# A cross-attention and expert kernel: the attention's output from rounded halves, the logits from the experts' copy

## Chip, cores and metric

One Trainium2 chip, one core. The metric is the device time of one execution in microseconds; the kernel before took 445.48 us (median of three runs, 445.24 to 451.82).

## The reference

```
def _L0_xattn_ref(modality1, modality2, ...):
    x1 = layernorm(modality1, ln1_g, ln1_b)      # modality1 = layernorm(x)
    x2 = layernorm(modality2, ln2_g, ln2_b)      # modality2 = ctx_768
    q = x1 @ Wq + bq
    k = x2 @ Wk + bk
    v = x2 @ Wv + bv
    attn = softmax(einsum('bqe,bke->bqk', q, k) * E ** -0.5)
    return einsum('bqk,bke->bqe', attn, v) @ Wo + bo
x = x + _L0_xattn_ref(_layernorm(x), ctx_768, ...)
x = x + _L0_ffn_ref(_layernorm(x), ...)          # 8 routed experts, the best 2 of each row, and a shared one
```

x is 32 x 112 x 256, ctx_768 is 32 x 375 x 192, and all is float32. The second line of logits in `_L0_ffn_ref` is `xf @ gate_w.T + lb_bias`; its sigmoid ranks the experts for each row.

## The kernel before

The weights are folded once: `A` is Wq, Wk and both gains in one matrix, `VO` (97 x 2 x 256) is Wv times Wo with the biases as one more row. The last row of `VO` is loaded by a DMA of SyncE (semaphore `bo_full`). Each of the 32 sequences b is then one attention: the context is normalised (`X2N`, GpSimd L656), transposed (`X2T`), scored against the queries (`s_ps`), and the softmax's numerators `P` (ScalarE L1226) are transposed (`PT`) and multiplied with `X2N` to give `ct_ps` (L1510). ScalarE copies that to `CT` (L1255) and TensorE multiplies `CT` with `VO` into `o_ps` (L1526), two float32 matmuls of 256 columns. VectorE then scales `o_ps` by the inverse row sum and adds it to the row of x (L948, semaphore `xmid_ready`).

Everything is a software pipeline. Each engine runs `step(i)` for i from -5 to 43, in program order, and the engines meet only at semaphores. In step i the scores of sequence i+1, the transposed numerators of i, the context product of i-1 and the output of i-2 are made. The order of an engine's work within a step is written out by hand:

- TensorE: in even steps the transposes of `N1` of two sequences (L1450); scores of i+1 (L1459); transposes of the context i+2 (L1470); in even steps the queries (L1481); transposes of `SEND` (L1492); transposes of `P` (L1499); `ct_ps` of i-1 (L1510); in some odd steps the logits (L1430) and counts; `o_ps` of i-2 (L1526).
- ScalarE: `X1T` and `q_t` in even steps, `X2T` (L1204), two copies of the transposed normalised rows, one to `XNT` (L1216, all rows, read by the experts) and one to `XNS` (L1219, a ring of four sequences, read by the logits), the exponentials of i+1 (L1226), `N1` of i+4 (L1235), `SEND` of i-3 (L1243), in steps 0 to 7 the high halves of the experts' weights (L1248), and last `CT` of i-1 (L1255).
- VectorE: inverse row sum, the negative maximum of the scores of i+1 (L935), `NM` (L919), the copy `PT` of i (L942), the sum into x of i-2 (L948), then `norms(i)` (the statistics of context and rows, and `var_eps`, which GpSimd turns into `rstd`), then a part of the routing of a block of four sequences from step 10 on: scoring, ranking, routing and placing take turns over four steps, scoring and routing in even steps.
- GpSimd: `rstd` (L648), `ctx_norm` of i+3 (L656), the rows sent to the experts' regions (indirect DMAs, L631).

Semaphores around the change: `ct_done` (TensorE has made `ct_ps`), `ct_ready` (ScalarE has copied it), `o_done`, `xmid_ready`, `xnt_ready` (counted up by both copies of the transposed rows). After step 35 or so the plan of the experts' tiles, the tiles themselves and the shared expert follow; the shared and routed experts already work with rounded halves: a value is rounded to the matmul format float32r by a ScalarE copy, VectorE or GpSimd subtracts that from the value for the low half, and three matmuls (high x high, high x low, low x high) take the place of a float32 one (L1377, L1411, L1602, L1619).

Of the kernel before, what the change touches and what calls it, by code (L numbers as in the profile page):

```python
# [18 lines left out]
F32 = mybir.dt.float32  # L19
# [14 lines left out]
def attention_and_experts(nc, x, ctx_in, wq_t, wq, wk_t, wk, wv_t, wv, wo, g2_rows, columns, b2_columns,  # L34
# [44 lines left out]
    with top:  # L79
# [103 lines left out]
        CT = sb("context_t", [FH, 2, 2, T])  # L183
        XNS = sb("xn_t", [128, DT, BLOCK])
# [35 lines left out]
        WQT, _ = over("xn_t", "wq_t_sb", [128, DT, D])  # L220
        WKT, _ = over("xn_t", "wk_t_sb", [128, DT, DC], skip=4 * DT * D)
# [4 lines left out]
        WV, _ = over("x_norm", "wv_sb", [DC // 2, 2, D], skip=8 * D)  # L226

# [45 lines left out]
        PAST, end = over("xn_t", "past", [NT, NB, E])  # L273
        OH, end = over("xn_t", "one_hot", [NT, NB, E], skip=end - where["xn_t"])
        OFT, end = over("xn_t", "of_tile_parts", [NT, 4, NB, E], skip=end - where["xn_t"])
        DIAG, end = over("xn_t", "tiles_diagonal", [NT, 4, NT], skip=end - where["xn_t"])
# [89 lines left out]
        ct_ready = sem("ct_ready")  # L366
        o_done = sem("o_done")
# [322 lines left out]
        def _(dve):  # L690
# [232 lines left out]
            def step(i):  # L923
# [15 lines left out]
                if valid(i):  # L939
                    dve.wait_ge(pt_done, i + 1)  # L940
                    need(dve, ct_done, i - 1)
                    nc.vector.tensor_copy(PT[:, i % 2, :, :].rearrange("p a b -> p (a b)"), pt_ps[0:KP, 0:KT * T])\  # L942
                        .then_inc(pt_ready, 1)
                if valid(i - 2):
                    b = i - 2
                    dve.wait_ge(inv_ready, b + 1)
                    dve.wait_ge(o_done, b + 1)
                    nc.vector.scalar_tensor_tensor(out=X[:, b, :], in0=o_ps[0:T, 0:D],  # L948
                                                   scalar=RL[:, b % 4:b % 4 + 1], in1=X[:, b, :],
                                                   op0=ALU.mult, op1=ALU.add).then_inc(xmid_ready, 1)  # L950
# [210 lines left out]
        def _(act):  # L1161
            def halves(n):
                need(act, g_done, 2 * (n - 1))
                need(act, u_done, 2 * (n - 1))
                act.wait_ge(xnt_ready, 2 * GROUP * (n + 1))
                nc.scalar.activation(XSH[:, n % 2, :, :], XNT[:, :, n * BLOCK:(n + 1) * BLOCK], ACT.Copy)\
                    .then_inc(xhi_ready, 1)
# [19 lines left out]
            def step(i):  # L1187
# [24 lines left out]
                if valid(i - 4):  # L1212
                    b = i - 4
                    act.wait_ge(xnt_done, b + 1)
                    need(act, lg_done, (b - 4) // 2 + 1)
                    nc.scalar.activation(XNT[:, :, b * T:(b + 1) * T],  # L1216
                                         tr_ps[:, 0:2 * T].rearrange("p (a b) -> p a b", b=T), ACT.Copy)\
                        .then_inc(xnt_ready, 1)
                    nc.scalar.activation(XNS[:, :, (b % 4) * T:(b % 4 + 1) * T],  # L1219
# [25 lines left out]
                if 0 <= i < CHUNKS:  # L1245
# [4 lines left out]
                        .then_inc(whi_ready, 1)  # L1250
                if valid(i - 1):
# [75 lines left out]
        def _(pe):  # L1327
# [71 lines left out]
            def down(n):  # L1399
                if n == 0:  # L1400
                    pe.wait_ge(dlo_ready, 1)
                    pe.wait_ge(ct_ready, B)
# [14 lines left out]
            def logits(i):  # L1417
                if i in LOGITS_AT:
                    p = LOGITS_AT[i]
                    pe.wait_ge(xnt_ready, 2 * (2 * p + 2))  # L1420
# [6 lines left out]
                    for jj in range(2):  # L1427
                        b = 2 * p + jj
                        for kt in range(DT):
                            last = nc.tensor.matmul(logits_ps(p)[:, jj * E:(jj + 1) * E],  # L1430
                                                    XNS[:, kt, (b % 4) * T:(b % 4 + 1) * T], GW[:, kt, :],
# [12 lines left out]
            def step(i):  # L1444
                if i % 2 == 0 and valid(i + 2):
                    pe.wait_ge(n1_ready, i + 4)
                    need(pe, xnt_ready, 2 * (i - 4))
# [37 lines left out]
                if valid(i - 4):  # L1485
                    b = i - 4
                    pe.wait_ge(xn_ready, b + 1)
                    need(pe, xnt_ready, 2 * b)
# [13 lines left out]
                if valid(i - 1):  # L1502
                    b = i - 1
                    pe.wait_ge(pt_ready, b + 1)
                    need(pe, ct_ready, b)
# [8 lines left out]
                if valid(i - 2):  # L1514
                    b = i - 2
                    pe.wait_ge(ct_ready, b + 1)
# [6 lines left out]
                    if b == 0:  # L1523
                        pe.wait_ge(bo_full, 16)
                    for h in range(2):
                        last = nc.tensor.matmul(o_ps[0:T, 0:D], CT[:, b % 2, h, :], VO[:, h, :],  # L1526
                                                start=h == 0, stop=h == 1)
# [6 lines left out]
                if i == 38:  # L1534
                    pe.wait_ge(part_ready, 1)
                    pe.wait_ge(xnt_ready, 2 * B)
# [170 lines left out]
```

## Time and profile before

| | |
|---|---|
| median of 3 runs | 445.48 us (445.24 to 451.82) |
| the profiled execution's own time | 448.27 us |
| its span in the profile | 446.4 us |
| mean granted clock of TensorE | 0.949 |

The profile comes from one execution, and its durations are compared with that execution's own time. A row of the timeline gives the start, the duration, the engine and line, what is written from what, and in brackets how long the engine sat idle before it and what released it. Two instructions without a wait between them overlap at their edges, so the start of one to the start of the next is the time that an instruction holds its engine. float32 matmuls appear as more than one record each (x4 for the two matmuls of `o_ps`).

### The profile page before, as it was taken

What the parts mean: (1) busy time and instruction counts of PE and PEld (TensorE: products, weight loads), DVE (VectorE), ACT (ScalarE), POOL (GpSimd) and SP (SyncE); (2) the same over time, 40 slices, a digit from 0 to 9 for tenths busy, and PEclk for the clock granted to TensorE, in tenths of its full rate; (3) what the DMA queues carried; (4) which work ended last, traced back from release to release, by engine and by line L of the source; (5) the groups of instructions that cost most, each with busy time, mean ns of one, the idle gap of its engine ahead of it and who ended that gap; (6) DMA issues with size and microseconds to landing.
All of it is one profiled execution on the core that took longest, in us unless ns stands there. A gap on an engine that the chain in (4) does not pass through costs nothing.

```text
span 446.4 us, 9692 instructions
## 1 busy us (share of the span) xinstructions
PE 388.8 (87%) x2600; PEld 336.9 (75%) x2600; DVE 279.5 (63%) x1113; ACT 222.0 (50%) x528; POOL 244.4 (55%) x287
## 2 busy tenths in 40 slices
PE   8877999999999999999898957679897878987974
PEld 8756778887878777788688845669787878876974
DVE  1454666667777987886749964546444446665584
ACT  1145677666565656656338503325545455554330
POOL 1273777543677878978667471123464645665500
PEclk9688999999999999999969986999999999999996
DMA  8462547421133222213321131224455778785552
GB/s 208 133 157 97 169 134 195 148 66 39 58 92 90 86 78 81 90 33 93 107 64 53 56 92 33 72 57 146 131 156 155 198 217 232 194 285 166 155 167 82
DMA packets 34741, 54.33 MB, mean 122 GB/s; under 512 B 5726, under 2 KB 23777, under 8 KB 34562
## 3 DMA queue, kind: packets, MB, share of 16 engines
q1 hardware_dynamic: 27106, 38.21, 30.6%
q0 software_dynamic: 6096, 14.75, 9.7%
q10 hardware_dynamic: 1488, 0.75, 0.6%
q8 instruction: 24, 0.39, 0.4%
q14 instruction: 27, 0.22, 0.2%
HBM read 34.23 MB, written 20.38 MB: 122 GB/s over the span
## 4 chain that ended last, share of the span: by engine, by line
PE 60%; DVE 18%; issue 9%; ACT 4%; another core or an unknown queue 4%; DMA 1%; POOL 1%; DVEq 1%; SPq 1%; ACTq 0%; POOLq 0%
PE x2t_ps L1602 11%; PE s_ps L1459 7%; PE ct_ps L1510 6%; PE q_ps L1481 6%; PE x2t_ps L1470 4%; PE o_ps L1526 4%; PE s_ps L1619 2%; DVE x_sb L856 2%; PE tr_ps L1450 2%; PE ct_ps L1411 2%; PE x2t_ps L1377 2%; PE pt_ps L1619 2%; PE o_ps L1411 2%; PE pt_ps L1499 2%
## 5 line engine op out<-in xcount | busy, mean ns | idle before, releaser
L681 POOL DMA_INDIRECT expert_rows<-tile_out,row_to x63 | 64.6, 1025 | 63.4 <-ACT tile_out L1313 49.5
L631 POOL DMA_INDIRECT token_rows<-send,send_rows x64 | 63.4, 990 | 20.7 <-issue 15.4
L648 POOL TENSOR_TENSOR rstd<-var_eps,minus_half 128x5 f32<-128x5 f32 x39 | 47.1, 1207 | 42.8 <-DVE var_eps L735 42.4
L656 POOL TENSOR_SCALAR ctx_norm<-ctx_raw,rstd,minus_mean_rstd 125x192 f32<-125x192 f32 x96 | 46.9, 499 | 22.3 <-issue 13.7
L1459 PE MATMUL s_ps<-ctx_norm_t,q_t 97*112 97x375 f32 x128 | 46.8, 488 | 2.9 <-ACT probs L1226 1.9
L1602 PE MATMUL x2t_ps<-gate_up_hi,tile_t_hi 128*128 x126 | 38.6, 306 | 11.6 <-issue 9.9
L1204 ACT ACTIVATE ctx_norm_t<-x2t_ps 97x750 f32<-97x750 f32 x32 | 25.5, 796 | 40.5 <-PE x2t_ps L1470 39.1
L1510 PE MATMUL ct_ps<-probs_t,ctx_norm 125*97 125x112 f32 x384 | 42.7, 261 | 0.0
L1602 PE MATMUL x2t_ps<-gate_up_lo,tile_t_hi 128*128 x126 | 38.2, 303 | 2.2 <-issue 2.1
L1510 PEld LDWEIGHTS ct_ps<-probs_t,ctx_norm 125*97 125x97 f32 x384 | 39.8, 166 | 0.0
L1602 PE MATMUL x2t_ps<-gate_up_hi,tile_t_lo 128*128 x126 | 35.4, 281 | 0.0
L1602 PEld LDWEIGHTS x2t_ps<-gate_up_hi,tile_t_hi 128*128 128x128 f32 x126 | 23.7, 188 | 15.5 <-issue 15.4
L948 DVE SCALAR_TENSOR_TENSOR x_sb<-o_ps,row_sum_inv,x_sb 112x256 f32<-112x256 f32 x32 | 15.5, 483 | 30.8 <-PE o_ps L1526 27.9
L1526 PE MATMUL o_ps<-vo_sb,context_t 97*112 97x256 f32 x128 | 33.7, 386 | 0.0
L1470 PEld LDWEIGHTS x2t_ps<-identity,ctx_norm 125*97 125x97 f32 x192 | 25.1, 170 | 10.5 <-POOL ctx_norm L656 3.8
L1459 PEld LDWEIGHTS s_ps<-ctx_norm_t,q_t 97*112 97x112 f32 x128 | 21.4, 179 | 14.2 <-issue 4.5
L707 DVE BATCH_NORM_STATS2 stats<-ctx_raw 125x6 f32<-125x192 f32 x96 | 27.9, 347 | 4.5 <-DMA ctx_raw<-in_ctx_in 4.5
L1305 ACT ACTIVATE tile_silu<-x2t_ps 128x256 f32<-128x256 f32 (+1 forms) x32 | 12.5, 389 | 35.6 <-PE x2t_ps L1602 21.1
L1110 DVE TENSOR_TENSOR tile_hidden<-x2t_ps,tile_silu 128x256 f32<-128x256 f32 (+1 forms) x32 | 13.4, 417 | 25.5 <-ACT tile_silu L1305 21.8
L1481 PE MATMUL q_ps<-x_norm_t,a_sb 128*97 128x224 f32 x128 | 27.7, 360 | 0.0
L1235 ACT ACTIVATE x_norm<-x_sb,minus_mean_rstd,rstd 112x256 f32<-112x256 f32 x32 | 19.3, 602 | 16.5 <-DVE minus_mean_rstd L919 16.5
L1470 PE MATMUL x2t_ps<-identity,ctx_norm 125*97 125x125 f32 x192 | 27.3, 280 | 0.1
(260 smaller groups left out, 1095.3 us busy)
## 6 DMA issues: line engine op xcount, KB each, us to landing
ctx_raw<-in_ctx_in SPq DMA_DIRECT2D x32, 281.2 KB
tile<-token_rows SPq DMA_DIRECT2D x63, 129.0 KB
back<-expert_rows SPq DMA_DIRECT2D x16, 448.0 KB, 5.4
x_sb<-in_x SPq DMA_DIRECT2D x8, 448.0 KB, 6.5
out<-x_sb SPq DMA_DIRECT2D x7, 448.0 KB
stage<-in_gate_up_t SPq DMA_DIRECT2D x8, 320.0 KB, 3.6
token_rows<-send SPq DMA_DIRECT2D x8, 129.0 KB, 3.4
token_rows<-send,send_rows POOLq DMA_INDIRECT x64
```

The lines of the kernel that those rows point to most:

```text
L631: nc.gpsimd.indirect_dma_start(token_rows, bass.IndirectOffsetOnAxis(ap=SLOT[:, b, k:k + 1], axis=0), SEND[0:T, b % RING, :], None, bounds ...
L648: nc.gpsimd.tensor_tensor(RS[:, j, :], VE[:, j, :], HALF[:, :], ALU.pow).then_inc(rstd_ready, 1)
L656: nc.gpsimd.tensor_scalar(X2N[:, (i + 3) % 4, t, 0:DC], RAW[:, (i + 3) % 4, t, :], RS[0:KP, j, t:t + 1], NM[0:KP, j, t:t + 1], ALU.mult, A ...
L681: nc.gpsimd.indirect_dma_start(expert_rows, bass.IndirectOffsetOnAxis(ap=DEST[:, p % DESTS, k:k + 1], axis=0), YO[p % OUTS][:, k, :], None ...
L707: nc.vector.bn_stats(ST[0:KP, t, :], RAW[:, (i + 4) % 4, t, :]).then_inc(ctx_stats, 1)
L1204: nc.scalar.activation(X2T[:, i % 2, :, :], x2t_ps[0:FH, :, 0:K], ACT.Copy).then_inc(x2t_ready, 1)
L1459: last = nc.tensor.matmul(s_ps[0:T, 0:K], QT[:, (b // 2) % 2, h, (b % 2) * T:(b % 2 + 1) * T], X2T[:, b % 2, h, :], start=h == 0, stop=h == 1)
L1470: last = nc.tensor.transpose(x2t_ps[0:FH, h, t * KP:(t + 1) * KP], X2N[:, b % 4, t, h * FH:(h + 1) * FH], ID[0:KP, 0:KP])
L1481: last = nc.tensor.matmul(q_ps[0:FH, h * 2 * T:(h + 1) * 2 * T], A[:, kt, h * FH:(h + 1) * FH], X1T[:, kt, :], start=kt == 0, stop=kt == D ...
L1510: last = nc.tensor.matmul(ct_ps[0:FH, h * T:(h + 1) * T], X2N[:, b % 4, t, h * FH:(h + 1) * FH], PT[:, b % 2, t, :], start=t == 0, stop=t ...
L1526: last = nc.tensor.matmul(o_ps[0:T, 0:D], CT[:, b % 2, h, :], VO[:, h, :], start=h == 0, stop=h == 1)
L1602: last = nc.tensor.matmul(g_ps[:, p % 2, k * 256:(k + 1) * 256], v[:, p % 2, cols], w[:, bass.ds(at + kt * 2 * TILE, 2 * TILE)], start=n = ...
```

## The change

`CT` becomes the rounded high half of the context product (the same ScalarE copy, now written as float32r), and VectorE makes `CTL`, the low half, from `ct_ps` minus `CT`, in step i ahead of the sum into x of sequence i-2. It waits for `ct_ready` of sequence i-1. `VO` is split once in step 1: ScalarE rounds it (`VOH`, with the wait for `bo_full` there), VectorE subtracts (`VOL`). The output is made by six float32r matmuls in place of two float32 ones. TensorE's waits for `ct_ready` become waits for `ctl_ready`. The second copy of the transposed rows (`XNS`) is gone, the logits read `XNT`, `xnt_ready` counts once a sequence, and ScalarE no longer waits for `lg_done` there. The region of `XNS` keeps a place of 960 elements for the setup's weights, the plan, `VOH` and `CTL`.

```diff
-        CT = sb("context_t", [FH, 2, 2, T])
-        XNS = sb("xn_t", [128, DT, BLOCK])
+        CT = sb("context_t", [FH, 2, 2, T], F32R)
+        sb("setup_and_plan", [128, 960])
...
+        VOL, _ = over("vo_sb", "vo_lo", [FH, 2, D], F32R)
+        VOH, end = over("setup_and_plan", "vo_hi", [FH, 2, D], F32R)
+        CTL, end = over("setup_and_plan", "context_t_lo", [FH, 2, 2, T], F32R, end - where["setup_and_plan"])
...
 (VectorE, step)
                     nc.vector.tensor_copy(PT[:, i % 2, :, :].rearrange("p a b -> p (a b)"), pt_ps[0:KP, 0:KT * T])\
                         .then_inc(pt_ready, 1)
+                if i == 1:
+                    dve.wait_ge(voh_ready, 1)
+                    nc.vector.tensor_tensor(VOL[:, :, :], VO[:, :, :], VOH[:, :, :].bitcast(F32), ALU.subtract)\
+                        .then_inc(vol_ready, 1)
+                if valid(i - 1):
+                    b = i - 1
+                    dve.wait_ge(ct_ready, b + 1)
+                    nc.vector.tensor_tensor(CTL[:, b % 2, :, :].rearrange("p a b -> p (a b)"), ct_ps[0:FH, 0:2 * T],
+                                            CT[:, b % 2, :, :].rearrange("p a b -> p (a b)").bitcast(F32),
+                                            ALU.subtract).then_inc(ctl_ready, 1)
                 if valid(i - 2):
...
 (ScalarE, halves)
-                act.wait_ge(xnt_ready, 2 * GROUP * (n + 1))
+                act.wait_ge(xnt_ready, GROUP * (n + 1))
 (ScalarE, step)
                     act.wait_ge(xnt_done, b + 1)
-                    need(act, lg_done, (b - 4) // 2 + 1)
                     nc.scalar.activation(XNT[:, :, b * T:(b + 1) * T],
-                                         tr_ps[:, 0:2 * T].rearrange("p (a b) -> p a b", b=T), ACT.Copy)\
-                        .then_inc(xnt_ready, 1)
-                    nc.scalar.activation(XNS[:, :, (b % 4) * T:(b % 4 + 1) * T],
                                          tr_ps[:, 0:2 * T].rearrange("p (a b) -> p a b", b=T), ACT.Copy)\
                         .then_inc(xnt_ready, 1)
...
+                if i == 1:
+                    act.wait_ge(bo_full, 16)
+                    nc.scalar.activation(VOH[:, :, :], VO[:, :, :], ACT.Copy).then_inc(voh_ready, 1)
                 if valid(i - 1):
...
 (TensorE, down(0))
-                    pe.wait_ge(ct_ready, B)
+                    pe.wait_ge(ctl_ready, B)
 (TensorE, logits)
-                    pe.wait_ge(xnt_ready, 2 * (2 * p + 2))
+                    pe.wait_ge(xnt_ready, 2 * p + 2)
-                                                    XNS[:, kt, (b % 4) * T:(b % 4 + 1) * T], GW[:, kt, :],
+                                                    XNT[:, kt, b * T:(b + 1) * T], GW[:, kt, :],
 (TensorE, step)
-                    need(pe, ct_ready, b)
+                    need(pe, ctl_ready, b)
...
-                    pe.wait_ge(ct_ready, b + 1)
+                    pe.wait_ge(ctl_ready, b + 1)
...
                     if b == 0:
-                        pe.wait_ge(bo_full, 16)
+                        pe.wait_ge(vol_ready, 1)
+                    n = 0
                     for h in range(2):
-                        last = nc.tensor.matmul(o_ps[0:T, 0:D], CT[:, b % 2, h, :], VO[:, h, :],
-                                                start=h == 0, stop=h == 1)
+                        for c, w in ((CT, VOH), (CT, VOL), (CTL, VOH)):
+                            last = nc.tensor.matmul(o_ps[0:T, 0:D], c[:, b % 2, h, :], w[:, h, :],
+                                                    start=n == 0, stop=n == 5)
+                            n += 1
```

The other `xnt_ready` waits of TensorE are halved in the same way, and what lay over `xn_t` lies over `setup_and_plan`.

## Rows read from the trace of the kernel before

**Rows 1.** The page: busy time, share of the span, instructions of each engine
```profile
PE 388.8 (87%) x2600; PEld 336.9 (75%) x2600; DVE 279.5 (63%) x1113; ACT 222.0 (50%) x528; POOL 244.4 (55%) x287
```

**Rows 2.** Busy time of the engines in two stretches of 50 us
```profile
60.00:110.00 50.00, 48.89 (x339) 40.63 (x338) 33.71 (x153) 35.44 (x89) 28.92 (x39) 1.00 0.39 115
160.00:210.00 50.00, 48.38 (x346) 40.27 (x346) 38.38 (x185) 30.97 (x79) 40.07 (x51) 1.00 0.24 69
```

**Rows 3.** The timeline, starts of pairs of steps: TensorE's transposes of N1
```profile
54.94 0.60 PE L1450 MATMUL tr_ps<-identity,x_norm 112*128 112x112 f32 x4 [0.71 <-ACT x_norm L1235]
66.45 0.60 PE L1450 MATMUL tr_ps<-identity,x_norm 112*128 112x112 f32 x4 [0.50 <-ACT x_norm L1235]
...
89.65 0.55 PE L1450 MATMUL tr_ps<-identity,x_norm 112*128 112x112 f32 x4
```

**Rows 4.** The timeline, VectorE, ScalarE and TensorE around one odd step with routing
```profile
193.97 0.37 ACT L1219 ACTIVATE xn_t<-tr_ps 128x224 f32<-128x224 f32 x1
194.21 0.60 ACT L1226 ACTIVATE probs<-s_ps,minus_max 112x375 f32<-112x375 f32 x1
...
195.68 0.48 DVE L948 SCALAR_TENSOR_TENSOR x_sb<-o_ps,row_sum_inv,x_sb 112x256 f32<-112x256 f32 x1 [1.59 <-PE o_ps L1526]
195.86 0.37 ACT L1255 ACTIVATE context_t<-ct_ps 97x224 f32<-97x224 f32 x1
...
199.63 0.53 DVE L935 TENSOR_REDUCE minus_max<-s_ps 112x1 f32<-112x375 f32 x1
...
200.20 0.57 ACT L1226 ACTIVATE probs<-s_ps,minus_max 112x375 f32<-112x375 f32 x1 [1.41 <-DVE minus_max L935]
...
200.76 0.59 ACT L1235 ACTIVATE x_norm<-x_sb,minus_mean_rstd,rstd 112x256 f32<-112x256 f32 x1
...
200.91 0.48 DVE L948 SCALAR_TENSOR_TENSOR x_sb<-o_ps,row_sum_inv,x_sb 112x256 f32<-112x256 f32 x1 [0.26 <-PE o_ps L1526]
201.25 0.59 ACT L1243 ACTIVATE send<-x_sb,minus_mean_rstd,rstd 112x256 f32<-112x256 f32 x1
...
201.40 0.60 PE L1450 MATMUL tr_ps<-identity,x_norm 112*128 112x112 f32 x4 [0.61 <-ACT x_norm L1235]
201.75 0.34 ACT L1255 ACTIVATE context_t<-ct_ps 97x224 f32<-97x224 f32 x1
...
204.80 0.53 DVE L935 TENSOR_REDUCE minus_max<-s_ps 112x1 f32<-112x375 f32 x1
```

**Rows 5.** Groups by line and shape: VectorE's subtraction at 256 columns, product at 128
```profile
L1103 DVE TENSOR_TENSOR tile_hidden_t_lo<-tr_ps,tile_hidden_t_hi 128x256 fp32r<-128x256 f32 x16 | 6.7, 416 | 2.0 <-ACT tile_hidden_t_hi L1298 2.0
...
L1110 DVE TENSOR_TENSOR tile_hidden<-x2t_ps,tile_silu 128x128 f32<-128x128 f32 x1 | 0.3, 291 | 1.8 <-ACT tile_silu L1305 1.8
```

**Rows 6.** The timeline of one early step, with the weights' high half on ScalarE
```profile
61.62 0.48 DVE L948 SCALAR_TENSOR_TENSOR x_sb<-o_ps,row_sum_inv,x_sb 112x256 f32<-112x256 f32 x1 [1.59 <-PE o_ps L1526]
...
66.80 0.72 ACT L1248 ACTIVATE gate_up_hi<-stage 128x640 fp32r<-128x640 f32 x1
67.42 0.34 ACT L1255 ACTIVATE context_t<-ct_ps 97x224 f32<-97x224 f32 x1
```

**Rows 7.** TensorE's timeline: the output's float32 matmuls and what follows; two float32r ones
```profile
206.94 1.03 PE L1526 MATMUL o_ps<-vo_sb,context_t 97*112 97x256 f32 x4
...
207.80 1.43 PE L1459 MATMUL s_ps<-ctx_norm_t,q_t 97*112 97x375 f32 x4
...
245.73 0.28 PE L1411 MATMUL o_ps<-down_hi,hidden_hi 128*112 128x256 f32 x1
245.85 0.28 PE L1411 MATMUL o_ps<-down_lo,hidden_hi 128*112 128x256 f32 x1
```

**Rows 8.** The page: TensorE's granted clock in 40 slices of 11.16 us
```profile
PEclk9688999999999999999969986999999999999996
```

**Rows 9.** TensorE's timeline: scores at half and full clock, and the idle times ahead
```profile
31.72 0.61 PE L1450 MATMUL tr_ps<-identity,x_norm 112*128 112x112 f32 x4 [1.93 <-ACT x_norm L1235]
32.17 2.37 PE L1459 MATMUL s_ps<-ctx_norm_t,q_t 97*112 97x375 f32 x4
...
39.00 1.49 PE L1459 MATMUL s_ps<-ctx_norm_t,q_t 97*112 97x375 f32 x4 [1.25 <-ACT probs L1226]
```

More of the change, by code:

```diff
@@ L217, in attention_and_experts @@
         DESTF = sb("row_to_f", [128, 2, 2])
-        WQT, _ = over("xn_t", "wq_t_sb", [128, DT, D])
-        WKT, _ = over("xn_t", "wk_t_sb", [128, DT, DC], skip=4 * DT * D)
+        WQT, _ = over("setup_and_plan", "wq_t_sb", [128, DT, D])
+        WKT, _ = over("setup_and_plan", "wk_t_sb", [128, DT, DC], skip=4 * DT * D)
         WVT, _ = over("x_norm_t", "wv_t_sb", [128, DT, DC])
@@ L226, in attention_and_experts @@
         WV, _ = over("x_norm", "wv_sb", [DC // 2, 2, D], skip=8 * D)
+        VOL, _ = over("vo_sb", "vo_lo", [FH, 2, D], F32R)
+        VOH, end = over("setup_and_plan", "vo_hi", [FH, 2, D], F32R)
+        CTL, end = over("setup_and_plan", "context_t_lo", [FH, 2, 2, T], F32R, end - where["setup_and_plan"])
+        assert end <= where["send"]
         SG, _ = over("stage", "silu", [128, 2, BLOCK])
@@ L270, in attention_and_experts @@
         assert end <= where["send"] + 4 * RING * SW
[L273 to L276, printed above, removed]
+        PAST, end = over("setup_and_plan", "past", [NT, NB, E])
+        OH, end = over("setup_and_plan", "one_hot", [NT, NB, E], skip=end - where["setup_and_plan"])
+        OFT, end = over("setup_and_plan", "of_tile_parts", [NT, 4, NB, E], skip=end - where["setup_and_plan"])
+        DIAG, end = over("setup_and_plan", "tiles_diagonal", [NT, 4, NT], skip=end - where["setup_and_plan"])
         assert end <= where["send"]
@@ L366, in attention_and_experts @@
         ct_ready = sem("ct_ready")
+        ctl_ready = sem("ct_lo_ready")
+        voh_ready = sem("vo_hi_ready")
+        vol_ready = sem("vo_lo_ready")
         o_done = sem("o_done")
@@ L1446, in step @@
                     pe.wait_ge(n1_ready, i + 4)
-                    need(pe, xnt_ready, 2 * (i - 4))
+                    need(pe, xnt_ready, i - 4)
                     for kt in range(DT):
@@ L1487, in step @@
                     pe.wait_ge(xn_ready, b + 1)
-                    need(pe, xnt_ready, 2 * b)
+                    need(pe, xnt_ready, b)
                     if i % 2 == 0:
@@ L1535, in step @@
                     pe.wait_ge(part_ready, 1)
-                    pe.wait_ge(xnt_ready, 2 * B)
+                    pe.wait_ge(xnt_ready, B)
                     pe.wait_ge(lg_ready, B // 2)
```

## The prediction

> **What bounds the kernel now.** I read the page first: TensorE is busy 388.8 of 446.4 us, VectorE 279.5, ScalarE 222.0 [rows 1]. Then the stretches: TensorE is full both from 60 to 110 us and from 160 to 210, but VectorE's busy time rises from 33.7 to 38.4 of 50 as the routing begins [rows 2]. The page alone says "TensorE bound, so cheaper matmuls pay". The timeline says less. A pair of steps (one set of transposes of N1 to the next, call its start T) takes 11.51 us early (54.94 to 66.45), 11.60 for the two pairs after that, and (201.40 - 89.65) / 9 = 12.42 us once routing runs [rows 3, 4]. At 201.40 TensorE had been idle 0.61 us for `x_norm` [rows 4]: in odd steps the lists of VectorE and ScalarE, not TensorE, set when the next pair starts. The chain in that row group is what the reader should see: the sum into x (195.68), VectorE's statistics and scoring, the maximum (199.63), exponentials (200.20), `x_norm` (200.76), transposes (201.40). ScalarE goes on with `send` (201.25) and only then `context_t` (201.75 to 202.09). VectorE's next sum into x starts at 200.91, more than a microsecond before that copy ends, because today it needs nothing of it.
>
> **The output's matmuls.** Two float32 matmuls hold TensorE from 206.94 to 207.80, 0.86 us; float32r matmuls of the same 256 columns follow each other at 0.12 us [rows 7], so six cost 0.72. Gain 0.14 us a step, 4.5 us over 32 steps if TensorE set the pace in all of them. The contraction is 97 rows where the shown ones have 128, so from both sides: 0.72, and, if each of the six cost what one float32 matmul does, 6 x 0.43 = 2.6 us. I take 0.72, the row of the same format.
>
> **The copy taken off ScalarE.** L1219 holds ScalarE 0.24 us (193.97 to 194.21) [rows 4]. In odd steps it buys nothing: ScalarE sits idle 1.41 us before the exponentials, until the maximum comes [rows 4]. In even steps the exponentials follow it directly, and it brings `context_t` forward by 0.24.
>
> **The subtraction added to VectorE.** The nearest forms take 416 ns at 256 columns and 291 at 128 [rows 5], 0.98 ns a column, so 224 columns take 385 ns. With 0.04 us from an engine's end to the next engine's start (200.16 to 200.20 [rows 4]) and a small overlap with its successor, I put 0.35 us between the end of `context_t` and the start of the sum into x (0.3 to 0.43). On its own that is 11 us of VectorE's time, and it would fit in VectorE's idle time.
>
> **The wait added to VectorE** is the term that matters. It sits before the sum into x, and behind it on VectorE are queued that sum, all of `norms`, the logits' bias, the routing, and the next maximum. On the result wait GpSimd's `rstd`, ScalarE's exponentials and `x_norm`, and so TensorE's next pair. `context_t` is last in ScalarE's step, behind exponentials that wait for VectorE's maximum. That closes a loop round two engines, once per step: sum into x, VectorE's list, maximum, exponentials, `x_norm`, `send`, `context_t`, subtraction, sum into x. Its length with scoring: 3.95 (195.68 to 199.63) + 0.57 + 0.56 + 0.49 + 0.50 (to 201.75) + 0.34 + 0.35 = 6.76 us. With ranking: 3.89 (200.91 to 204.80) and the same 2.81 = 6.70 [rows 4]. The pair is 13.46 us; the other two steps of every four carry slightly lighter lists, so I take 13.3 on average, against 12.42. That is 0.88 more for each of the nine pairs from 89.65 to 201.40: **+7.9 us** (bounds: 0.5 a pair if some of the list slips in beside the wait, 1.05 at 13.46: 4.5 to 9.5).
>
> Before routing, in steps 1 to 7, ScalarE also makes the weights' high half ahead of `context_t`, which lengthens the loop although VectorE's list is short: 61.62 to 67.76 (67.42 + 0.34) and 0.35 is 6.49 a step, 12.98 a pair against 11.5 to 11.6 [rows 3, 6]. Two such pairs: **+2.9 us** (2 to 3.2). The pair between step 8 and step 10 has neither. There the even step decides: `context_t` would end at 196.23 - 0.24 = 195.99 on the clock of rows 4, and the sum into x would start at 196.34 instead of 195.68, 0.66 later. I take **+0.6**. Step 1 has the split of `VO`, a copy and a subtraction of 512 columns in front of the first `norms` that matter. From 0 (VectorE sits idle 1.59 us before its sum for TensorE [rows 6], which may take it) to 2.4 (two instructions of at most 0.8 each, the wait for the copy on top); I take **+1.0**. After step 28 the stretch without `x_norm` and the switch to the experts: the same wait in four steps, part of it covered by sends on GpSimd, 0 to 2, **+1.0**.
>
> The logits' other source, the renumbered counts and TensorE's new waits cost nothing: `CTL` of a sequence is made one VectorE step before TensorE needs it. Without that cover each would add the rest of VectorE's list to `ct_ps`. No DMA moves, and `bo_full` is long there in step 1.
>
> **TensorE's clock.** With the longer pair TensorE's idle time before the transposes of N1 grows from 0.61 to 0.61 + 0.88 + 2 x 0.14 = 1.8 us. The trace has the clock at 2.4 GHz through idle times up to 1.25 us (before 39.00), and at 1.2 GHz right after one of 1.93 us (before 31.72): the scores then took 2.37 us instead of 1.43 to 1.49 [rows 9]. From 45 us to 220 us the page shows no slow slice [rows 8]; afterwards 1.8 us per pair lies between the two cases, so some pairs should start at 1.2 GHz. One costs 0.9 us on the scores and as much again on what follows, of which part hides behind VectorE: 1.0 a fall, and three falls, **+3 us** (0 to 12). The Trainium skill (TensorE: Matmul & The Clock Gate, "What's actually happening") has the slow clock as the default that activity must lift, which speaks against this change: it buys matmul time and pays in idle time. Taken strictly it makes every pair of the longer loop start slow, the third case below.
>
> Sum: 7.9 + 2.9 + 0.6 + 1.0 + 1.0 + 3 = 16.4 us. The profiled execution took 448.27 us (span 446.4), which gives 464.7; its own time lies 2.8 us above the median of the runs, 445.48, so for a median I forecast **462.0 us**. TensorE's saved 4.5 us are not subtracted: they fall into its idle time.
>
> **The rivals.**
> 1. *The wait costs less than the loop says, 450 us, no change that can be told.* For it: even steps hold 1.59 us of VectorE's idle time [rows 4, 6], and there `context_t` (195.86) starts only 0.18 after the sum into x. If odd steps too found the copy ready within 0.4 us, pairs would pay 0.2 to 0.3 (11 of them, 3) and the early steps 2, with no fall of the clock: +5, 450.5 on the median's scale. Against it: the odd step's 202.09 against 200.91.
> 2. *The pace stays TensorE's, 441 us, faster.* The mechanism: six float32r matmuls free 4.5 us, and the subtraction runs wholly in VectorE's idle time. It needs `context_t` to end before VectorE is done with `PT`; from that point on the gain is kept, 445.5 - 4.5 = 441. In even steps it nearly holds, in odd ones ScalarE would have to be 1.2 us earlier, and taking 0.24 us off it does not do that.
> 3. *The clock falls in nearly every pair, 472 us.* Thirteen falls at 1.0 instead of three: +10 over the forecast. For it: 1.8 us is nearly the 1.93 before which it fell. Against: the trace has idle times up to 1.25 at full clock, and the work around them is dense.
>
> **How the numbers follow.** Forecast 0.63, rival 1 0.18, rival 2 0.04, rival 3 0.15. The forecast's own range, from the sums of the bounds that can occur together, is 454 to 469. The range that leaves out 2 in 10 reaches down to rival 1 and up to rival 3: 451 to 473. About 2%, 8.9 us (454.4), can be told from no change. Slower by over 2%: nearly all of the forecast (0.61) and rival 3, 0.76. Within 2%: 0.20. Faster: 0.04.
>
> **What would show it.** Right: in odd steps VectorE's subtraction starts 0.04 us after `context_t` ends and has an idle time of about 1 us before it, released by ScalarE; pairs of 13.3 us in the routed steps and 13.0 in the early ones; the output's six matmuls 0.12 us apart; TensorE idle 1.5 to 2 us before L1450; a few half-clock slices between 40 and 220 us. The forecast is wrong if pairs stay at 12.4 (rival 1 or 2), and its clock term is wrong if no slice or nearly all slices show a fall. If the output's matmuls are 0.2 us apart or more, the format's price was misread; the loop would hide it in odd steps.

## The result, and the profile after

The changed kernel takes 482.54 us (median of 10 runs, 465.33 to 487.3) against 446.56 us of the kernel before (10 runs, 445.24 to 452.16). It is slower. The ratio, 1.043 with the 95% interval [1.033, 1.053], comes from the two of the ten runs whose mean granted clock was 0.95 (465.33 and 467.6 us); the eight others, at 0.89 to 0.91, took 481 to 487 us and are 8% above before. The profiled execution of after took 489.47 us, its span is 487.6, its mean granted clock 0.89. The forecast was 462.0, its range 451 to 473: the direction is as forecast and two runs lie in the range, but the usual time lies above it.

The page of after, busy time and granted clock in 40 slices of 12.19 us (before: [rows 1, 8]), then its three groups that bear on the change (busy, mean ns, idle time before them and its releaser), and below them two groups of before:

```profile
PE 413.0 (85%) x2664; PEld 357.4 (73%) x2664; DVE 286.7 (59%) x1146; ACT 215.6 (44%) x497; POOL 244.4 (50%) x287
...
PEclk9689989987889878888798997688999999998896
...
L960 DVE TENSOR_TENSOR context_t_lo<-ct_ps,context_t 97x224 fp32r<-97x224 f32 x32 | 12.5, 392 | 47.0 <-ACT context_t L1273 47.0
...
L1241 ACT ACTIVATE probs<-s_ps,minus_max 112x375 f32<-112x375 f32 x32 | 18.5, 579 | 31.9 <-DVE minus_max L944 31.9
L1468 PE MATMUL tr_ps<-identity,x_norm 112*128 112x112 f32 x64 | 11.8, 318 | 23.9 <-ACT x_norm L1250 23.9
```

```profile
L948 DVE SCALAR_TENSOR_TENSOR x_sb<-o_ps,row_sum_inv,x_sb 112x256 f32<-112x256 f32 x32 | 15.5, 483 | 30.8 <-PE o_ps L1526 27.9 <-issue 2.5
...
L1226 ACT ACTIVATE probs<-s_ps,minus_max 112x375 f32<-112x375 f32 x32 | 18.6, 580 | 14.0 <-DVE minus_max L935 13.4
```

TensorE has cheaper matmuls and is yet busy 24 us longer: its granted clock is under nine tenths in all but one of the slices from 97 us to 244, where before had an unbroken row of nines from 45 to 223 [rows 8]. The subtraction costs 392 ns (385 was forecast), 12.5 us in all. VectorE is idle for 47.0 us before it, waiting for the copy. That is not all new: before, VectorE was idle for 30.8 us at nearly the same place, ahead of the sum into x and mostly for TensorE's `o_ps`. The exponentials wait 31.9 us for VectorE's maximum, against 13.4.

The timeline of after from one odd step into the next even one (start, duration, idle time before), to be laid beside [rows 4]:

```profile
135.93 0.39 DVE L960 TENSOR_TENSOR context_t_lo<-ct_ps,context_t 97x224 fp32r<-97x224 f32 x1 [1.94 <-ACT context_t L1273]
136.23 0.48 DVE L967 SCALAR_TENSOR_TENSOR x_sb<-o_ps,row_sum_inv,x_sb 112x256 f32<-112x256 f32 x1
...
140.18 0.53 DVE L944 TENSOR_REDUCE minus_max<-s_ps 112x1 f32<-112x375 f32 x1
...
140.75 0.57 ACT L1241 ACTIVATE probs<-s_ps,minus_max 112x375 f32<-112x375 f32 x1 [2.46 <-DVE minus_max L944]
141.31 0.59 ACT L1250 ACTIVATE x_norm<-x_sb,minus_mean_rstd,rstd 112x256 f32<-112x256 f32 x1
141.80 0.59 ACT L1258 ACTIVATE send<-x_sb,minus_mean_rstd,rstd 112x256 f32<-112x256 f32 x1
...
141.96 1.01 PE L1468 MATMUL tr_ps<-identity,x_norm 112*128 112x112 f32 x4 [1.58 <-ACT x_norm L1250]
142.30 0.34 ACT L1273 ACTIVATE context_t<-ct_ps 97x224 fp32r<-97x224 f32 x1
...
142.67 0.39 DVE L960 TENSOR_TENSOR context_t_lo<-ct_ps,context_t 97x224 fp32r<-97x224 f32 x1 [1.47 <-ACT context_t L1273]
142.76 2.71 PE L1477 MATMUL s_ps<-ctx_norm_t,q_t 97*112 97x375 f32 x4
142.98 0.47 DVE L967 SCALAR_TENSOR_TENSOR x_sb<-o_ps,row_sum_inv,x_sb 112x256 f32<-112x256 f32 x1
...
149.80 0.51 DVE L951 COPY probs_t<-pt_ps 125x336 f32<-125x336 f32 x1 [2.31 <-PE pt_ps L1517]
...
152.44 0.48 DVE L967 SCALAR_TENSOR_TENSOR x_sb<-o_ps,row_sum_inv,x_sb 112x256 f32<-112x256 f32 x1
```

Each link of the prediction's loop is there, and from one sum into x to the next it takes 142.98 - 136.23 = 6.75 us (6.76 was forecast). But TensorE had been idle 1.58 us before the transposes, its transposes take 1.01 us instead of 0.60 and its scores 2.71 instead of 1.43: half clock (the granted clock is 0.50 from 141.96 to 146.00). And then VectorE waits 2.31 us for TensorE before it can copy `probs_t`. From the start of the pair, 141.96, to the next sum into x it is 10.48 us; before it was 195.68 - 189.05 = 6.63 (the sum of [rows 4], the transposes of that pair in the trace of before at 189.05).

The starts of pairs and the scores of two of them, TensorE's timeline of after (before: [rows 3]):

```profile
43.68 0.60 PE L1468 MATMUL tr_ps<-identity,x_norm 112*128 112x112 f32 x4 [1.03 <-ACT x_norm L1250]
56.77 0.60 PE L1468 MATMUL tr_ps<-identity,x_norm 112*128 112x112 f32 x4 [1.97 <-ACT x_norm L1250]
57.21 1.43 PE L1477 MATMUL s_ps<-ctx_norm_t,q_t 97*112 97x375 f32 x4
...
69.83 0.76 PE L1468 MATMUL tr_ps<-identity,x_norm 112*128 112x112 f32 x4 [2.36 <-ACT x_norm L1250]
84.17 0.60 PE L1468 MATMUL tr_ps<-identity,x_norm 112*128 112x112 f32 x4 [1.17 <-ACT x_norm L1250]
96.52 0.60 PE L1468 MATMUL tr_ps<-identity,x_norm 112*128 112x112 f32 x4 [0.86 <-ACT x_norm L1250]
...
157.95 0.60 PE L1468 MATMUL tr_ps<-identity,x_norm 112*128 112x112 f32 x4 [0.98 <-ACT x_norm L1250]
158.39 2.21 PE L1477 MATMUL s_ps<-ctx_norm_t,q_t 97*112 97x375 f32 x4
...
234.75 1.01 PE L1468 MATMUL tr_ps<-identity,x_norm 112*128 112x112 f32 x4 [1.93 <-ACT x_norm L1250]
```

Early pairs take 13.09 and 13.06 us; the third, in which the clock falls, 14.34; the one without the weights' high half 12.35. The nine routed pairs take (234.75 - 96.52) / 9 = 15.36 us, against 12.42. Of the 41.2 us by which the span grew, 0.05 lie before 43.68, 6.8 between there and the first routed pair, 26.5 in the nine routed pairs, and 7.9 behind them.

The clock is not decided by the idle time right before the transposes alone. The pair at 56.77 began after 1.97 us of it, its scores took 1.43 us and its granted clock was 1.00 throughout; the one at 157.95 began after 0.98 us, its scores took 2.21 and its granted clock was 0.87. In the nine routed pairs starts after 0.86 to 0.99 us take turns with starts after 1.57 to 1.93, and the granted clock is 0.86 to 0.88 in the former pairs and 0.79 to 0.80 in the latter.

### The profile page after: what moved, and what is told of

Its sections match the earlier page's. It is cut to its first block, busy times and chain, and to the rows that moved or that the text cites. A ratio compares the mean times of both kernels' runs of the same rounds, so it can differ in the third digit from the quotient of the medians.

```text
span 487.6 us, 9794 instructions
## 1 busy us (share of the span) xinstructions
PE 413.0 (85%) x2664; PEld 357.4 (73%) x2664; DVE 286.7 (59%) x1146; ACT 215.6 (44%) x497; POOL 244.4 (50%) x287
## 4 chain that ended last, share of the span: by engine, by line
PE 44%; issue 17%; DVE 15%; ACT 8%; POOL 5%; another core or an unknown queue 2%; DVEq 1%; ACTq 0%; POOLq 0%
PE x2t_ps L1623 11%; PE s_ps L1477 6%; PE q_ps L1499 5%; PE x2t_ps L1488 3%; PE pt_ps L1640 2%; PE tr_ps L1468 2%; PE o_ps L1429 2%; PE ct_ps L1429 2%; PE s_ps L1640 2%; ACT x_norm L1250 2%; POOL rstd L657 2%; POOL token_rows L640 2%; ACT probs L1241 1%; DVE x_sb L865 1%
## 5 line engine op out<-in xcount | busy, mean ns | idle before, releaser
L1477 PE MATMUL s_ps<-ctx_norm_t,q_t 97*112 97x375 f32 x128 | 58.6, 591 | 2.5 <-ACT probs L1241 1.4
L1488 PEld LDWEIGHTS x2t_ps<-identity,ctx_norm 125*97 125x97 f32 x192 | 31.4, 212 | 15.2 <-issue 8.6
L1623 PE MATMUL x2t_ps<-gate_up_lo,tile_t_hi 128*128 x126 | 39.2, 311 | 3.6 <-issue 3.6
L960 DVE TENSOR_TENSOR context_t_lo<-ct_ps,context_t 97x224 fp32r<-97x224 f32 x32 | 12.5, 392 | 47.0 <-ACT context_t L1273 47.0
L1477 PEld LDWEIGHTS s_ps<-ctx_norm_t,q_t 97*112 97x112 f32 x128 | 24.3, 210 | 15.1 <-issue 8.8
L1488 PE MATMUL x2t_ps<-identity,ctx_norm 125*97 125x125 f32 x192 | 34.1, 327 | 0.5 <-POOL ctx_norm L665 0.5
L1623 PEld LDWEIGHTS x2t_ps<-gate_up_hi,tile_t_hi 128*128 128x128 f32 x126 | 24.2, 192 | 13.8 <-issue 13.4
L1499 PE MATMUL q_ps<-x_norm_t,a_sb 128*97 128x224 f32 x128 | 33.7, 416 | 0.0
L1241 ACT ACTIVATE probs<-s_ps,minus_max 112x375 f32<-112x375 f32 x32 | 18.5, 579 | 31.9 <-DVE minus_max L944 31.9
L1468 PE MATMUL tr_ps<-identity,x_norm 112*128 112x112 f32 x64 | 11.8, 318 | 23.9 <-ACT x_norm L1250 23.9
L1129 DVE TENSOR_TENSOR tile_hidden<-x2t_ps,tile_silu 128x256 f32<-128x256 f32 (+1 forms) x32 | 13.4, 417 | 28.0 <-ACT tile_silu L1323 24.4
L1499 PEld LDWEIGHTS q_ps<-x_norm_t,a_sb 128*97 128x97 f32 x128 | 26.1, 213 | 4.5
```

Source lines behind the costliest of these rows:

```text
L1241: nc.scalar.activation(P[:, (i + 1) % 2, :], s_ps[0:T, 0:K], ACT.Exp, bias=NMAX[:, (i + 1) % 4:(i + 1) % 4 + 1], accum_out=L[:, (i + 1) % ...
L1477: last = nc.tensor.matmul(s_ps[0:T, 0:K], QT[:, (b // 2) % 2, h, (b % 2) * T:(b % 2 + 1) * T], X2T[:, b % 2, h, :], start=h == 0, stop=h == 1)
L1488: last = nc.tensor.transpose(x2t_ps[0:FH, h, t * KP:(t + 1) * KP], X2N[:, b % 4, t, h * FH:(h + 1) * FH], ID[0:KP, 0:KP])
L1499: last = nc.tensor.matmul(q_ps[0:FH, h * 2 * T:(h + 1) * 2 * T], A[:, kt, h * FH:(h + 1) * FH], X1T[:, kt, :], start=kt == 0, stop=kt == D ...
L1623: last = nc.tensor.matmul(g_ps[:, p % 2, k * 256:(k + 1) * 256], v[:, p % 2, cols], w[:, bass.ds(at + kt * 2 * TILE, 2 * TILE)], start=n = ...
```

## The experiments

The expectations call the loop a ring. The ratios below are to the kernel before as it ran beside each kernel; its median was 452.75, 448.94 or 451.92 us there, so times are best compared by their ratios.

**The changed kernel once more**, unedited.

> The changed kernel once more, for a second trace of it. Theory 1 (the wait in VectorE's list closes a ring with ScalarE): pairs of routed steps are 13.2 to 13.5 us wherever the clock stays at 2.4 GHz. Theory 2 (the clock adds most of the time): the pairs of a run differ by the clock alone; those at half clock take 14.7 to 16 us, so a trace with few falls spans 464 to 467 us and one with falls in every pair 485 to 488.

It took 490.61 us at a mean clock of 0.895, with routed pairs of 14.7 to 16.0 us in the same order as the first profile's (15.09, 15.8, 15.07, 15.72, 15.08 at the end of both but for 0.01 here and there). The pattern of falls is not one execution's accident.

**Filled: the same kernel with more work for TensorE.** Its twelve steps 5, 7, ... 27 end in six matmuls that nobody reads:

```diff
+                    if i % 2 == 1 and 5 <= i <= 27:
+                        pe.wait_ge(xnt_ready, i - 3)
+                        pe.wait_ge(x1t_ready, (i + 1) // 2 + 1)
+                        for _ in range(6):
+                            nc.tensor.matmul(tr_ps[:, 0:128], ONES[:, :], ONES[:, :], start=True, stop=True)
```

> The changed kernel with six more matmuls of 112x128 by 128 columns (about 1.3 us, their output is never read) where TensorE idles at the end of each odd step from 5 to 27. Theory 2: the clock stays at 2.4 GHz from 45 to 220 us, pairs go to the ring's 13.2 to 13.5, every run lies at 462 to 467 us, where the changed kernel mostly takes 481 to 487: more work, 15 to 20 us less time. Rival (the long runs have another cause, as DMAs or GpSimd): the time stays at 481 to 487 or grows by the matmuls.

It took 467.57 us (464.91 to 468.96), ratio to before 1.028 [1.021, 1.036]: more work, and 15 us less than the median of the changed kernel, 23 less than the run above on the same chip. Two stretches, the nine routed pairs of after and then of the filled kernel (window, length, PE, PEld, DVE, ACT, POOL busy, granted clock, DMA share, GB/s):

```profile
97.00:235.00 138.00, 125.17 (x794) 103.48 (x793) 90.42 (x430) 66.06 (x161) 79.14 (x101) 0.84 0.19 57
```

```profile
96.00:218.00 122.00, 117.80 (x904) 101.74 (x903) 89.60 (x430) 66.76 (x161) 78.78 (x101) 1.00 0.22 65
```

The stretch of the filled kernel has 110 matmul records more (six float32 matmuls are 12 records), and TensorE is busy 7.4 us less. The other engines do the same work in both. Its starts of pairs and the filling of one pair:

```profile
43.85 0.60 PE L1468 MATMUL tr_ps<-identity,x_norm 112*128 112x112 f32 x4 [1.03 <-ACT x_norm L1250]
...
83.06 0.60 PE L1468 MATMUL tr_ps<-identity,x_norm 112*128 112x112 f32 x4
...
95.72 0.55 PE L1468 MATMUL tr_ps<-identity,x_norm 112*128 112x112 f32 x4
...
147.85 1.50 PE L1554 MATMUL tr_ps<-ones 112*128 112x128 f32 x12
149.19 0.55 PE L1468 MATMUL tr_ps<-identity,x_norm 112*128 112x112 f32 x4
...
217.71 0.60 PE L1468 MATMUL tr_ps<-identity,x_norm 112*128 112x112 f32 x4 [0.18 <-ACT x_norm L1250]
```

This execution separates the clock from the rest: its span is 463.0, 16.6 us over before, of which 0.2 lie before 43.85, 4.8 in three early pairs of 13.07 (before 11.48), 1.1 in the pair after them, 10.2 in nine routed pairs of 13.55, and 0.3 behind. It is 24.6 us shorter than the profiled execution of after; 7.6 of these lie behind the routed pairs, where the granted clock was 0.94 against 0.91.

But it is no clean ruler, because the filling's own work counts too. The six matmuls hold TensorE 1.34 us (147.85 to 149.19) and leave no idle time before the transposes, and the pair after the early ones, at a granted clock of 1.00 in both kernels, takes 12.66 us here and 12.35 in after. So 16.6 us is the most that everything but the clock can have cost, and 24.6 the least that the clock did. The kernel with the copy moved in odd steps, below, gives the other end.

**The wait alone**: the kernel before, with one wait more on VectorE.

```diff
+                if valid(i - 1):
+                    dve.wait_ge(ct_ready, i)
                 if valid(i - 2):
```

> The kernel before with one line more: VectorE waits for the context's copy of sequence i-1 ahead of the sum into x. No subtraction, float32 matmuls, both copies of the transposed rows. Theory 1: the ring is 0.31 shorter a step than with the subtraction, so pairs of 12.8 to 13.0 in routed steps and 12.3 to 12.6 early, +7 to +10 us at full clock, and falls of the clock on top (455 to 475 us). Rival (the subtraction's work or the matmuls are what costs): within 2 us of before.

460.08 us (455.55 to 467.69), ratio 1.019 [1.013, 1.026]. Routed pairs took 12.66 to 13.52 us, 13.10 on average against 12.42, with 0.6 to 1.2 us of idle time on TensorE before most of them and a granted clock of 1.00. A wait with no work behind it costs about 2% of the kernel.

**The subtraction alone**: the kernel before, with a subtraction of the same size that waits for nothing.

```diff
+                if valid(i - 1):
+                    nc.vector.tensor_tensor(SPARE[:, :, :], A[0:FH, :, 0:T],
+                                            A[0:FH, :, FA - T:FA],
+                                            ALU.subtract)
```

> The kernel before with a subtraction of 97x224 on VectorE at the place of the change's, that waits for nothing and that nobody reads. Ring theory: the 0.4 us lies ahead of the sum into x, which had slack in one step of two, so +0.2 to +0.5 us a pair: routed pairs 12.4 to 12.9 us, +2 to +6 us in all, 448 to 455 us. Rival (VectorE's load alone is what costs, the wait nothing): pairs of 13.0 us and more, 458 us or more.

449.17 us, ratio 0.997 [0.992, 1.002]. The last four routed pairs took 12.75 us on average against 12.55 of before: 0.2 a pair for two subtractions that take VectorE 0.46 us each, which over the whole kernel is within the measurement. (One earlier pair, with a fall of the clock in it, took 13.87.) The subtraction reads SBUF where the change's reads `ct_ps`, and takes a little longer than its 0.39.

**The matmuls without the low half.** This kernel leaves the context's low half out; the third matmul of each head takes the high half again.

```diff
-                        for c, w in ((CT, VOH), (CT, VOL), (CTL, VOH)):
+                        for c, w in ((CT, VOH), (CT, VOL), (CT, VOH)):
```

(VectorE's subtraction and its wait are gone, and TensorE waits for `ct_ready` as before.)

> Leaves the context's low half out: no subtraction and no wait on VectorE, the third matmul of each head takes the high half again, so six matmuls a step and their durations stay. If the wait and the subtraction are what costs, this is at the pace of before or a little under it: routed pairs of TensorE's transposes of N1 12.1 to 12.7 us, idle ahead of them 0.6 or less, no more falls of the clock than before, 438 to 448 us. If the six matmuls, the rounded weights or the logits' other operand cost something of their own, it stays over 452 us.

445.5 us (442.22 to 447.75), ratio 0.996 [0.992, 1.000], routed pairs 12.03 to 12.6. All the rest of the change together, the cheaper matmuls, the split of `VO`, the logits' other operand, costs nothing that can be told and gives next to nothing.

**The second copy gone**: the kernel before, with the logits reading `XNT` and ScalarE's copy into `XNS` left out.

```diff
-                                                    XNS[:, kt, (b % 4) * T:(b % 4 + 1) * T], GW[:, kt, :],
+                                                    XNT[:, kt, b * T:(b + 1) * T], GW[:, kt, :],
```

> The kernel before with ScalarE's second copy of the transposed rows left out and the logits' matmuls reading the first copy; nothing else. Forecast's step: 0.24 us a step off ScalarE, hidden in one step of two, so 0 to -3 us. Rival: the copy spaced ScalarE's work so that taking it away saves all 32 x 0.24 = 7.7 us, 438 us. Against both: 2 us or more slower by a change in when the clock falls.

447.15 us, ratio 0.995 [0.989, 1.000]. Of the 7.7 us taken off ScalarE some 2.4 show (0 to 4.8), and the routed pairs of its profile are those of before (12.18 to 12.75 us against 12.2 to 12.75).

**The low half made later**: right after the sum into x in even steps, at the end of VectorE's list in odd steps.

```diff
+                if i % 2 == 0:
+                    low_half(i)
                 if i > 0:
                     norms(i)
...
+                if i % 2 == 1:
+                    low_half(i)
```

> The subtraction that makes the context's low half is moved: behind the sum into x in even steps, to the end of VectorE's list in odd ones. Same work, same matmuls, only the place of the wait differs. If the wait's place is the cause: the ring is open, routed pairs fall to 12.5 to 12.8 us, TensorE's idle time before the transposes of N1 to 1 us or less, the clock stays up, 446 to 451 us. If the added 0.39 us of VectorE's work is the cause: no better than 460. If the format of the matmuls or the moved buffers are the cause: unchanged, 465 to 485.

A miss: 468.18 us (463.22 to 469.36), ratio 1.026 [1.016, 1.036]. Pairs of 12.3 to 13.0 us stand beside ones of 14.0 to 15.5, with a fall of the clock in all of the long ones but one. By the expectation this would make VectorE's added work the cause, which the kernel with the subtraction alone rules out. The wait itself is nearly gone: in the whole trace VectorE is idle for the copy twice, 1.0 us together. Two costs had been left out. Behind the sum in even steps the subtraction puts 0.3 us in front of `norms`. And at the end of the list, TensorE's `ct_ps` waits for it when the list runs late, three times, 3.9 us together. Why the clock fell in the other long pairs is not shown. One of the late lists:

```profile
187.68 2.63 DVE L742 TENSOR_SCALAR var_eps<-mean_var 128x4 f32<-128x4 f32 x1
188.18 2.10 POOL L648 TENSOR_TENSOR xn_lo<-xn_t_all,xn_hi 128x896 fp32r<-128x896 f32 x1
...
191.53 0.38 DVE L936 TENSOR_TENSOR context_t_lo<-ct_ps,context_t 97x224 fp32r<-97x224 f32 x1
...
192.06 1.17 PE L1534 MATMUL ct_ps<-probs_t,ctx_norm 125*97 125x112 f32 x10 [1.46 <-DVE context_t_lo L936]
```

**The copy moved ahead on ScalarE, odd steps**: from behind `x_norm` and `send` to ahead of the exponentials, in steps 5, 7, ... 27.

```diff
+                if i % 2 == 1 and 5 <= i <= 27:
+                    context(i)
                 if valid(i + 1):
                     act.wait_ge(max_ready, i + 2)
```

> The changed kernel with ScalarE's copy of the context ahead of the exponentials in the odd steps from 5 to 27; its subtraction stays where it is on VectorE. Ring theory: the copy then no longer waits behind exponentials, x_norm and the send, so the ring from the sum into x through them is open in those steps; what is left is TensorE's own pace and 0.8 us a pair more on VectorE: pairs 12.4 to 13.2 us, idle ahead of the transposes under 1.3 us, the clock above 0.94, 449 to 462 us. If the subtraction's wait is not set by what stands ahead of the copy on ScalarE, the pairs stay at 14.7 to 16.0 and the time over 478 us.

479.99 us (477.5 to 482.98), ratio 1.068 [1.060, 1.077]: nothing gained, where 449 to 462 was expected. The timeline tells why:

```profile
120.06 0.47 DVE L967 SCALAR_TENSOR_TENSOR x_sb<-o_ps,row_sum_inv,x_sb 112x256 f32<-112x256 f32 x1
120.59 0.60 PE L1474 MATMUL tr_ps<-identity,x_norm 112*128 112x112 f32 x4 [0.96 <-ACT x_norm L1260]
...
124.66 0.79 ACT L1237 ACTIVATE q_t<-q_ps,c_sb 97x224 f32<-97x224 f32 x2 [0.72 <-PE q_ps L1505]
...
125.18 0.51 DVE L951 COPY probs_t<-pt_ps 125x336 f32<-125x336 f32 x1 [0.83 <-PE pt_ps L1523]
...
125.57 0.59 ACT L1251 ACTIVATE probs<-s_ps,minus_max 112x375 f32<-112x375 f32 x1
...
127.62 0.39 DVE L960 TENSOR_TENSOR context_t_lo<-ct_ps,context_t 97x224 fp32r<-97x224 f32 x1 [1.93 <-ACT context_t L1211]
127.93 0.48 DVE L967 SCALAR_TENSOR_TENSOR x_sb<-o_ps,row_sum_inv,x_sb 112x256 f32<-112x256 f32 x1
...
133.64 1.01 PE L1474 MATMUL tr_ps<-identity,x_norm 112*128 112x112 f32 x4 [1.56 <-ACT x_norm L1260]
134.44 2.71 PE L1483 MATMUL s_ps<-ctx_norm_t,q_t 97*112 97x375 f32 x4
...
141.52 0.51 DVE L951 COPY probs_t<-pt_ps 125x336 f32<-125x336 f32 x1 [3.71 <-PE pt_ps L1523]
...
149.65 0.60 PE L1474 MATMUL tr_ps<-identity,x_norm 112*128 112x112 f32 x4 [0.97 <-ACT x_norm L1260]
```

The sum at 120.06 did come sooner, half a microsecond ahead of the transposes, and it bought nothing: the even step is paced by TensorE, from the transposes (120.59) over scores and `q_ps` to ScalarE's `q_t`, its copy to `XNT` and the exponentials, and only then over `x_norm`, `send`, `context_t` and the subtraction to the sum at 127.93. That is 7.34 us, and 5.71 from there to the next transposes: 13.05. Before the change the same two stretches were 6.63 and 5.72 (from 189.05 in the trace of before to 195.68, and to 201.40 [rows 4]). So the price of such a pair at full clock is that the even step's sum into x, which used to wait for `o_ps`, now comes 0.71 us later. In odd steps the copy's wait lies off the longest path, and the even step's is on it. The same rows show what a fall costs. With the clock at 2.4 GHz it is 4.59 us from the transposes to VectorE's `probs_t` (120.59 to 125.18); with it at 1.2 GHz for most of the way (mean granted clock 0.57) it is 7.88 (133.64 to 141.52), and VectorE waits 3.71 us in place of 0.83. This one execution holds both regimes: routed pairs of 12.7 and 13.05 us up to 133.64 at a granted clock of 1.00, then the first fall among them, 16.01, and from there on 15.10, 15.82, 15.07, 15.73, 15.07, with a granted clock of 0.79 to 0.87 in every one.

**The copy moved ahead in even steps as well**, between the exponentials and `x_norm`, steps 2 to 29, and, next to it, **in even steps alone**:

```diff
+                if i % 2 == 0 and first(i):
+                    context(i)
...
-                if valid(i - 1):
...
+                if not first(i):
+                    context(i)
```

> The changed kernel with ScalarE's copy of the context ahead of the exponentials in odd steps (as in the run before) and between the exponentials and x_norm in even steps, steps 2 to 29. In the run before, the even steps' subtraction still waited 1.81 us for the copy, which stood behind x_norm and the send (2 x 0.6 us). Ring theory: the even steps' sum into x now comes 0.8 to 1.2 us sooner, the ring is no longer the longest path, pairs fall from 13.05 to 12.2-12.6 us, idle ahead of the transposes of N1 0.8 us or less, no run of falls of the clock: 444 to 454 us. Rival (VectorE's list with the subtraction is the bound by itself): pairs stay at 12.9 us or more, 455 us or more.

> The changed kernel with the copy of the context moved in even steps alone, between the exponentials and x_norm; odd steps as they were. Ring theory: half of the ring is opened, pairs 12.4 to 13.0 us without falls, 450 to 462 us; if idle ahead of the transposes stays over 1.5 us, falls of the clock add about 2 us each and it is over 465 us.

Both: 457.48 us (451.51 to 460.27), ratio 1.008 [1.003, 1.014]. Even steps alone: 453.46 us (450.49 to 455.34), ratio 1.005 [1.001, 1.009]. One copy of 0.35 us, moved past two instructions of ScalarE in every second step, takes back nearly all that the change cost. The second lies in its expected 450 to 462 us. The first misses its 444 to 454: why moving the odd steps' copy too brings nothing more is not shown. The rows of the second:

```profile
138.28 0.60 PE L1477 MATMUL tr_ps<-identity,x_norm 112*128 112x112 f32 x4
...
143.52 0.58 ACT L1252 ACTIVATE probs<-s_ps,minus_max 112x375 f32<-112x375 f32 x1
...
144.09 0.35 ACT L1214 ACTIVATE context_t<-ct_ps 97x224 fp32r<-97x224 f32 x1
...
144.47 0.39 DVE L960 TENSOR_TENSOR context_t_lo<-ct_ps,context_t 97x224 fp32r<-97x224 f32 x1 [0.42 <-issue]
...
144.80 0.48 DVE L967 SCALAR_TENSOR_TENSOR x_sb<-o_ps,row_sum_inv,x_sb 112x256 f32<-112x256 f32 x1
...
150.90 0.60 PE L1477 MATMUL tr_ps<-identity,x_norm 112*128 112x112 f32 x4 [0.47 <-ACT x_norm L1263]
```

From the transposes to the sum it is 6.52 us in place of 7.34, the pair 12.62, TensorE idle 0.47, and the scores take 1.43 us at every start of a routed pair. With the copy moved in odd steps as well, late pairs are as long (12.6 to 12.85) while TensorE idles up to 1.14 us, and one pair (13.73) holds a fall.

**Both copies moved, and filled** with three matmuls in place of six.

> The first kernel of this call with three matmuls of 112x128x128, whose results nobody reads, at the end of the odd steps 5 to 27. If idle time is what lets the clock fall there, it is as fast as the first of this call or faster by up to 5 us; if TensorE's own work is the bound there by now, it is slower by what it adds, 12 x 0.2 = 2 to 3 us.

456.27 us (455.91 to 459.85), ratio 1.015 [1.007, 1.022], no gain over the unfilled ones (their intervals overlap). The filling's own work shows in the pairs: late ones of 13.30 and 13.28 us stand where the unfilled kernel had 12.85 without a fall of the clock.

## Why the prediction was right and where it was wrong

- *The wait closes a loop*: the wait is the cause, but the loop is not the one that was drawn. The wait alone costs 2%, the subtraction without it nothing that can be told, and taking both away brings the time of before back. Rivals 1 and 2 fall. The 6.75 us from sum to sum, against 6.76, confirm the durations on the way and not that this way sets the pace. With the copy moved in odd steps the sum stood 0.53 us ahead of the transposes, where in after it came 1.02 us behind them (142.98 and 141.96), and the pair stayed at 13.05. The way that sets the pace goes in the even step from the transposes through TensorE to the exponentials and `context_t`, and makes the sum 0.71 us later. The prediction had this term, "0.66 later", but used it for one pair only; for nine routed pairs it gives 9 x 0.66 = 5.9 us in place of 7.9. The price per routed pair, forecast as 0.88, measured 0.51 in the kernel with the copy moved in odd steps (12.93 on average before its first routed fall), 0.68 with the wait alone and 1.13 in the filled kernel, which has its filling in it.
- *Early pairs*: 12.98 forecast, 13.09 and 13.06 measured. The size agrees by luck as much as by reason, as the way is again the even step's: with the copy moved in odd steps from step 5 on, the pair from step 4 kept 13.05, and with it moved in even steps it took 11.76. The prediction took two such pairs; there are three, which is 4.8 us (filled) in place of 2.9. The pair after them: +0.6 forecast, +0.8 measured.
- *Step 1 and the end*: 2.0 forecast, 0.2 + 0.3 = 0.5 in the filled kernel.
- *The output's matmuls and the copy off ScalarE*: the matmuls are 0.12 us apart as forecast (89.83, 89.95, 90.07, 90.19 in the trace of after). The gain of both falls into idle time: 0.4% in the runs without the low half, 0.5% for the copy alone, both with intervals that end at 1.00.
- *Everything but the clock*: 13.4 us forecast. The filled kernel gives 16.6 as the most. With 0.51 for each routed pair in place of its 1.13, and 0.8 for the pair after the early ones, it is about 10.6, an estimate from the rows above. The forecast lies between the two, with one term too high and one too low.
- *TensorE's clock* is the step that failed. The prediction had three falls of 1.0 us, "+3 us (0 to 12)". The profiled execution has one in each of the nine routed pairs and one before them, and the clock's part is 489.47 - 464.91 = 24.6 us at the least, some 30 with the estimate above. That longer idle time brings the falls was right: filling it brought the granted clock back to 1.00 in the whole stretch. Reading a fall from the idle time right before the transposes, between 1.25 us and 1.93, was not: falls came after 0.86 to 0.99 us too, and none after 1.97. The number of falls was rival 3's, to which I gave 0.15. And a fall costs 15.36 - 13.55 = 1.8 us a pair by the filled kernel, and 15.36 - 12.93 = 2.4 by the two regimes of the kernel with the copy moved in odd steps (94.84 to 133.64 in three pairs, 149.65 to 226.44 in five), not 1.0. I let part of it hide behind VectorE, but in the even step the longest path runs through TensorE: from the transposes to the sum into x it takes 10.48 us with a fall in it, in place of 7.34. Rival 3 at the lower price, 13.4 + 13 x 1.8 = 37 us over 445.5, would have said 482.
- What made the number of falls so high is shown only in part. In the kernel with the copy moved in odd steps, every second pair began with 1.56 us of idle time before the first routed fall and with 1.93 (at 164.75) behind it, which speaks for each fall preparing the next. Against it, a fall does not always bring another: after the early one (69.83 to 84.17 in after, granted clock 0.88) the next pair had 1.00. The changed kernel's own runs, near 466 us at a clock of 0.95 and near 483 at 0.90, look like the same two regimes. What decides between them stays open.

That a small cause is multiplied so is the Trainium skill's warning (TensorE: Matmul & The Clock Gate, "HAM oscillation — how this bites in real kernels": a loop that keeps stalling spends a large share of its time throttled). The trace agrees, with granted clocks of 0.84 and 1.00 in the same nine pairs.

## What to carry to other kernels

A wait in front of the rest of an engine's list costs what it closes into a loop, so follow the awaited value backward on its producer's engine, and through every engine that this one waits for in turn. A measured time that fits one loop does not show that this loop sets the pace; moving one wait out of it does. Here the copy stood behind two instructions that did not need to go first, and moving it took back nearly the whole loss. When a change lengthens a period that TensorE's clock just survives, price the clock as a regime and not as a few events: take the fall's full cost on every link where another engine waits for TensorE, times all periods, and give that case a real chance. A filler that does nothing useful shows in a single run whether idle time on TensorE is what costs; its own work has to be taken off before it measures how much.

## What the hardware showed unexpectedly

A tiny operation of VectorE can be held for the whole of one of GpSimd's. `var_eps` on 128x4 takes 0.17 us as a rule. In the fence of the later low half it took 2.63 us, and ended 0.03 us after GpSimd's `xn_lo` (188.18 + 2.10 = 190.28, against 190.31). The trace of before has the same: 2.26 us at 153.18 beside an `xn_lo` from 153.31 to 155.41. The four such `xn_lo` that ran beside the pipeline in these two traces each held a `var_eps` so. The Trainium skill (SBUF — State Buffer, "SBUF: two separate sides") has VectorE, in some of its operations, and GpSimd share one pair of ports as an exclusive lock, which goes to whichever starts first and is held for a whole instruction. The trace agrees on the hold and not on who goes first, as far as its starts tell: VectorE's instruction is shown 0.13 to 0.5 us before GpSimd's, and it is VectorE's that is held.
